# One pool of eight PSUM banks in place of four rings, and a new order of the steps

**Profile.** How to read it: one execution, slowest core, us unless ns; L and a number is a source line. 1 busy time by engine, 2 the same in 40 slices (tenths; PEclk the granted TensorE clock), 3 DMA queues, 4 the chain that set the end, 5 groups by cost and what they waited for, 6 DMA issues and landing times.

```text
span 541.9 us, 7913 instructions
## 1 busy us (share of the span) xinstructions
PE 435.5 (80%) x2653; PEld 209.1 (39%) x2653; DVE 417.9 (77%) x836; ACT 268.8 (50%) x552; POOL 117.6 (22%) x151
## 2 busy tenths in 40 slices
PE   1943156697899779877978999999779899999887
PEld 1513134344344225322433444663233333335265
DVE  6977868878898996999889877788696877373054
ACT  1620012243575514616614667666467366867773
POOL 7910211301211610400311011322110202020131
PEclk9975757888999998899979999999999999999999
DMA  6200000058138210000000470302840000000001
GB/s 160 62 1 0 0 1 0 1 129 195 28 97 195 61 39 2 1 0 1 2 1 0 106 172 2 74 2 70 185 98 1 2 0 2 1 2 21 0 2 59
DMA packets 30343, 24.03 MB, mean 44 GB/s; under 512 B 4832, under 2 KB 30048, under 8 KB 30304
## 3 DMA queue, kind: packets, MB, share of 16 engines
q1 hardware_dynamic: 29792, 23.46, 18.0%
q10 hardware_dynamic: 512, 0.07, 0.1%
HBM read 6.67 MB, written 4.19 MB: 20 GB/s over the span
## 4 chain that ended last, share of the span: by engine, by line
PE 52%; DVE 31%; ACT 6%; issue 5%; POOL 3%; DMA 2%; SPq 1%; ACTq 0%; DVEq 0%; POOLq 0%
PE bank L1056 47%; DVE mx L974 7%; DVE my L974 6%; PE bank L1063 3%; ACT probs L716 3%; DVE xn L809 2%; DVE drive L836 1%; DVE bst L800 1%; DVE qm L882 1%; POOL rstd L536 1%; DVE bscale L875 1%; POOL probs L588 1%; DVE qm L881 1%; PE bank L1145 1%; DVE bmax L874 1%
## 5 line engine op out<-in xcount | busy, mean ns | idle before, releaser
L716 ACT ACTIVATE probs<-bank 128x512 f32<-128x512 f32 (+1 forms) x304 | 162.2, 575 | 80.0 <-PE bank L1056 77.7
L974 DVE TENSOR_REDUCE mx<-bank 128x1 f32<-128x512 f32 (+3 forms) x216 | 134.2, 663 | 31.3 <-PE bank L1056 30.3
L1056 PE MATMUL bank<-Ks,Qs 120*128 120x512 f16 (+3 forms) x384 | 114.3, 338 | 24.7 <-DVE mx L974 12.7
L1056 PE MATMUL bank<-Qs,Ks 121*128 121x512 f16 (+3 forms) x384 | 102.4, 331 | 11.3 <-ACT probs L716 7.9
L588 POOL TENSOR_SCALAR_AFFINE_SELECT probs<-probs 128x512 f32<-128x512 f32 x64 | 45.5, 712 | 173.2 <-ACT probs L716 173.2
L1056 PE MATMUL bank<-probs,vaug 128*32 128x512 f32 (+3 forms) x768 | 81.6, 502 | 1.3 <-POOL probs L588 1.0
L1056 PEld LDWEIGHTS bank<-Ks,Qs 120*128 120x128 f16 x384 | 37.3, 98 | 84.0 <-DVE mx L974 44.1
L1056 PEld LDWEIGHTS bank<-Qs,Ks 121*128 121x128 f16 x384 | 31.8, 98 | 92.0 <-ACT probs L716 72.9
L974 DVE TENSOR_REDUCE my<-bank 128x1 f32<-128x384 f32 (+3 forms) x88 | 52.5, 639 | 3.4 <-PE bank L1056 2.4
L1056 PE MATMUL bank<-mask_qk,identb 128*128 128x128 bf16 x256 | 50.9, 225 | 0.0
L1063 PE MATMUL bank<-ident,xn 128*128 128x128 f32 x80 | 15.3, 322 | 29.7 <-DVE xn L809 15.1
(11 more groups left out here) (160 smaller groups left out, 635.6 us busy)
## 6 DMA issues: line engine op xcount, KB each, us to landing
Qs<-rsplit SPq DMA_DIRECT2D x48, 128.0 KB
Ks<-rsplit SPq DMA_DIRECT2D x48, 128.0 KB
split_scratch<-split SPq DMA_DIRECT2D x24, 128.0 KB, 2.4
Qs<-split_scratch SPq DMA_DIRECT2D x16, 96.0 KB
Ks<-split_scratch SPq DMA_DIRECT2D x16, 96.0 KB
out_dram<-x SPq DMA_DIRECT2D x4, 256.0 KB, 2.3
x<-L_attn_x_dram SPq DMA_DIRECT2D x2, 256.0 KB, 3.2
cossin<-rotary_dram SPq DMA_DIRECT2D x1, 512.0 KB, 3.9
```

Source lines behind the costliest of these rows:

```text
L716: nc.scalar.activation(probs[k % 2][:, h0:h0 + nh, 0:w], src, ACT.Exp, scale=SCALE).then_inc(s_exp, 1)
L974: nc.vector.tensor_reduce(dst, src, AX, ALU.max).then_inc(s_mx, 1)
L1056: return nc.tensor.matmul(o, l, r, start=start, stop=stop)
```

**Old kernel.**

| | before |
|---|---|
| median of 3 runs | 543.18 us (542.47 to 550.7) |
| the profiled execution | 543.68 us, its span 541.9 us |
| TensorE matmul (PE) busy | 435.5 us, 80% |
| TensorE weight load (PEld) busy | 209.1 us, 39% |
| VectorE (DVE) busy | 417.9 us, 77% |
| ScalarE (ACT) busy | 268.8 us, 50% |
| GpSimd (POOL) busy | 117.6 us, 22% |
| chain that ended last | PE 52%, DVE 31%, ACT 6%, issue 5% |
| mean granted TensorE clock | 0.934 of full speed |

**Task.**

```python
x = x + L0_attn(layernorm(x))   # in_proj to xs, z (256 each); conv of 3 over time; one sigmoid gate per time step;
                                # scan h = g*h + (1-g)*xs; out_proj of (h * silu(z) + D * xs)
x = x + L0_ffn(layernorm(x))    # gate/up/down (128-352-128), every linear on inputs and weights quantized to fp4 in blocks of 16
x = x + L1_attn(layernorm(x))   # below
x = x + L1_ffn(layernorm(x))    # ternary weights, rms-normed inputs, 128-512-128, exact gelu

# L1_attn: 16 heads of 8, rotary part of 32 shared by all heads, causal, T = 1024, batch 2
scores = einsum('bqhd,bkhd->bhqk', q, k) + einsum('bqr,bkr->bqk', q_rope, k_rope)[:, None]
w = softmax(where(causal, -inf, scores / sqrt(HD + D_R)))
out = einsum('bhqk,bkhd->bqhd', w, v).reshape(B, T, 128) @ W_o
```

**Patch.**

```diff
--- before.py
+++ after.py
@@ -57,21 +57,21 @@
 
 C = (0, 1)
 QUANT_PARTS = 5
-RINGS = dict(score=(0, 1), max=(2, 3), value=(4,), side=(5, 6, 7))
+RINGS = dict(score=range(8), max=range(8), value=range(8), side=range(8))
 TRACKS = {"m": ("mixer0",), "n": ("mixer1",), "w": ("weights",), "a": ("front", 0, 0), "b": ("front", 0, 1), "c": ("front", 1, 0),
           "d": ("front", 1, 1), "e": ("ternary", 0, 0), "f": ("ternary", 0, 1), "g": ("ternary", 1, 0), "h": ("ternary", 1, 1),
           "s": ("attend",), "v": ("weigh",), "x": ("maxima",), "o": ("outs",)}
 ORDER = (
-    "mmmmmmwmmmmmmmmmnnnmmmmmmmmmmmmmamabaabaaabbbbwabwbwwaanaaaaawwaaaaaaaaaaabbaabaaababbbbaaaaaaanbbbbbbbnbbbnnnnxxxxbxbxx"
-    "xxbxxbxxxxxxxxxxxxsssbxxsssxxssxssxbvsssxxbvssxxnbvssbvxsvssxbbssxxbsssxvosssvsnnsnvsvvsnsossxxnnxxnxxnnvsssssssxxxbsxnx"
-    "xvvssxxnssssxxvvnsnnssxxosssvssxxvsxsnsxxvvvxoxxoxxxxxxxxxxxxnssxxssxxcssxxscccsvcssndssvssossvssvessssssssccvssvssseeee"
-    "exvdvxvoxxxxxcxxxxxxxxxxxxxxxxxdcddssssdsdcssvcccsxxcsssvsssccssvssccsxssvssccxvssescccsssvscsccvvvoxxxxxxxxxxxxxxdexxxc"
-    "xcxxxxxxcxxcxssxxsxsxcsssxxsvscxsvcxxsscxxcxcccsxxsdscsvxxssvxxsssxsxxxsvssxxsxsssdvsdvssxsxssvddvsdddssvssxxssvssdssvsx"
-    "xssvssdxxssosddxssesvsdsxxsvdssddvssddvvxssxxossxdxsvssxosxsssdxxvssxdddxvvvoossxsxsxssxsexsxssvssdxsxvxssxdxvvvxxxoxdxx"
-    "sxsxsxsxdxxssdssddxvssesssvseesvsvvssffessdoxxvxxxxxssxxxsxssfexxxxvxxxxssxxxxxxxxsssxxexevvvxxsssossxxssvsxsxsosxxsvsxs"
-    "osgsvxssvsxsfsssxxsssvsssxvgsxsxvvvoxxxxxxxxxexxxeesxxssxsxsxssxxsvssxxvxsxssxxsesxsxvxssxgxvxxssxxxsssxsxsvsxsssxxfvssx"
-    "vssxxsxsvvssxvssfssvsxsxsxsxsvssfssvsossgxxsssvssssvxxsfvsvxxvoxxffxgxxxxxxxexfeefssffssfssvssgssvssssssvssvssssssssvsss"
-    "vssgvvvfgogoohgfghfhgggghggfhgghhhhhhhhhhhhh"
+    "mmmmmmmmmmmmmmmmmwmmmmmmmmmmmambaaabaaabbabbbbwwwwaawaaaaaaaaaaaaaaaabbaaaaaabwbbaabaaaaabbbbbbbbbbbxxxxxxbxxxxxxxxxxxbx"
+    "bbxxxxxssssbsbxxssssxvssxxxssxxvssvssbxxsvssxxsssssnnbvvsxxxssvsnbsbvvvsnnoosssxxsnsxxxsxvxxxssssbssbxnnnnbnnnvnssvssnnv"
+    "vbxsxxssssxsssoxxxxvsssvxsxxxxxvsvvoxxxxxxxxxnxxxxnxsssssssnnnnnxnxxvsssssvsnnxxsssvncsssssvssssxxccovssssvscsccocvvvxox"
+    "xxxxxxxxxxxxcxccxxxxxnxdxxxxxsssssssvdesssssvssssvsssssdddddccccvscccssssvscxccscsvsscccvvvccoxxxxxxxxxxxxxxxxxxxxxcdccc"
+    "xcxxxdscsssxxsxxcxxvcsxxxxxscsccssssxvsssscxxxcxvsxxssxxxxssvxxssssvsxxxssedxxvssvssxssxsxxxvvxsssxsvssvsssssseeeeoddddv"
+    "sssssevsssssdddxdvsvssssxddddvsssssvvsssdddssxxvssdsoxxvssxoxxxexxvdvovxddoxxxsssdsssdxssxssxxxvsssvssdxxxvvvdxxxoxdxxxx"
+    "xsssxxddxddsssssssxvsssdvsseevsssssvvsesesssoxxxxxxxxexvxssexxxxsxxexvsxxsxxxvvvxxxxxxxxxeeosssxxssxxxssvsssssvssssfxvss"
+    "ssfvsxxsssxxxxssvsssxvsxxovsvovoxxxxxxxxxxxxfxxxxssxssssxxxssvxxxssssvxxxssvxxssxxssssxxxsxxvsxxsssvxxxsssvxxssvssxssxsx"
+    "xvsxsssvvxxssssvxxxssssxggvssxssvssssssfvsssxvsosfvvvoxxxxxgxxxxffexxefeesssssssgsvssssvssssvsssssvssssfsvsssvssfeeevvvg"
+    "foffgfffogoggffghhhgggghggfghghhghhhhhhhhhhh"
 )
```

**Outcome.** Faster: a run takes 6.0% less time than it did.

The changed kernel took 511.07 us (median of 4 runs, 509.03 to 515.68), the kernel before 543.32 us. The ratio is 0.940 with a 95% interval of 0.934 to 0.947: 32 us faster, where 13 had been forecast.

A forecast was written before the change was run, and what follows sets the result against it. VectorE was taken to bound the kernel from 115 to 290 us, TensorE from 290 to 490, held up by small rings. Half of 25.6 us of short waits, 13 us, off 543.2 gave 530 us, range 518 to 543.

The forecast's parts named there:

- the small rings: TensorE's fills wait for banks behind maxima and exponentials, 25.6 us in short waits; half, 13 us, comes off.
- longer runs of scores and maxima: The merge over eight banks groups them, so a matrix product hides the tail of the one before; no figure of its own.
- 31.1 us: Idle time that can be had: VectorE's 18.0 us before 290 us and TensorE's 13.1 after, some of it true dependences.
- The head: First 115 us: side tracks already draw on all eight banks, only the step order is new; nothing put down.
- the tail: Last 52 us: a chain that banks hardly touch.
- The way to no gain: Scores behind long runs of maxima wait 0.68 us for a reduction, once in each of 16 units: 11 us come back.

The follow-up runs named there:

- four banks: The changed kernel, its new order kept, with a pool of four banks instead of eight: 593.99 us, ratio 1.092 to the kernel before.

**Why the gain came, and why the prediction fell short.**

The main cause: the new order of the steps is worth 30 us, and only with the pool of eight banks. The pool with the old order took 541.5 us, 0.4% less than before; the new order on the old rings took 617.1 us; both together take 511.1. The gain shows as less idle time of VectorE. Between the first and the last row maximum VectorE has about 300 us of work in every kernel measured; before the change it was idle there for 63.1 us, after it for 43.2, and this stretch gave 23.1 of the 28 us between the two profiled spans. Of the 19.9 us, 11.2 had stood before its reductions of maxima, behind TensorE's fills, and 6.8 before results of ScalarE.

Point by point:

- The only term of the sum was the small rings: of the 25.6 us that TensorE stood behind maxima and exponentials that still held their banks, half would come off the time. This step failed. With the pool alone the bank waits fell by 14.9 us, close to the 13 that the forecast took off, and the kernel gained 2. TensorE stood elsewhere instead: at the turn of a unit's maxima, which needs VectorE's last reduction, 20.8 us and not 4.0; VectorE was idle for 66.0 us among the maxima, no less than before. TensorE's clock was also granted a little less, which may have eaten 7 or 8 us, an estimate from two runs of the kernel before; how the missing gain divides between the two stays open. Moved waits alone are no bar to a gain, for in the changed kernel the turn's waits are 15.2 us.
- The larger failure is a term put at nothing: the new order was to put longer runs of scores and maxima together, so that one matmul hides the tail of another, and the sum has no figure for it. Under the pool the order is worth 541.5 - 511.1 = 30 us, nearly the whole gain. Longer runs are not the reason: with scores and maxima alternated again within every six steps, and so about as many runs as in the old order, the new order still took 518.8 us, and the old one, with as few runs as the new, took 551.9.
- From 290 to 490 us TensorE was said to bound the kernel, with 13.1 us idle, and with VectorE's 18.0 before that 31.1 us were all that could be had. The time came down by 32 us, but not by this path: among the maxima TensorE's own idle time went only from 40.4 to 37.6 us. The bound was read from the fuller engine. VectorE had 46.6 us idle in that stretch (200 - 153.4), and another list could take from these. A TensorE that is 93% busy did not prove to be the limit: its busy time in the maxima stretch fell by 20 us with nearly the same matmuls to do (2133 and 2117), since overlapped matmuls count once. With the pool alone it fell by 10 us there and the stretch was no shorter.
- The head, up to the first maximum, was given nothing and the tail called a chain that banks hardly touch. The head gave 4.5 us, and from the last maximum to the end it is 53.2 us before and 52.8 after: the tail was right.
- The way to no gain (scores waiting behind a burst of maxima that fills all banks) hardly occurs in the changed kernel, where scores wait 0.4 us for such reductions. With the pool and the old order it is there, 4.7 us.

That it got faster was forecast rightly, but for a reason that alone gives 2 us: that the direction came out is in good part luck.

What stays open is which feature of the new order feeds VectorE better. Taking only the attention tracks from the new order, or only the others, gave 587.3 and 585.9 us, slower than either order whole under the eight banks, so these runs don't tell what each half brings. From 240 to 340 us of the profile VectorE is busy for 93.3 us after and for 86.6 before, as the rows show (before, then after); which step moved there does it was not isolated.

```profile
240.00:290.00 50.00, 40.69 (x228) 17.93 (x228) 44.79 (x83) 20.70 (x51) 7.84 (x9) 0.93 0.00 1
290.00:340.00 50.00, 48.78 (x321) 20.66 (x320) 41.77 (x86) 34.91 (x70) 7.12 (x10) 1.00 0.32 76
```

```profile
240.00:290.00 50.00, 44.91 (x270) 21.00 (x266) 48.16 (x92) 24.37 (x53) 7.82 (x9) 0.93 0.07 18
290.00:340.00 50.00, 49.29 (x399) 25.72 (x392) 45.09 (x93) 34.98 (x82) 13.19 (x19) 1.00 0.35 79
```

**What to carry to other kernels.**

More buffers and a new order of the steps are one change and not two: the buffers gave 2 us with the old order, and the order cost 73 us with the old buffers. So judge buffers by the order that they allow, and merge anew after every change of them; an order mixed from the two was worse than both under the same eight banks. Before counting an engine's short waits as gain, look for the next place where it meets the same partner: if that partner is no earlier there, the waits only move. And where three engines share the work, look at the idle time of each one, not only at the fullest.

**What the runs showed of the hardware.**

The granted clock of TensorE changed with the order and the banks: over the stretch of the maxima it was 0.98 before, 0.97 with the change, 0.94 with the pool alone and 0.92 with the new order on the rings. Between the levels of 1.2 and 2.4 GHz these are means over the stretch. TensorE was idle in these stretches for 40.4, 37.6, 51.3 and 84.8 us. With the pool alone its stops behind readers of banks had fallen by 14.9 us and its waits at the turn of the maxima had grown by 16.8, with single ones of up to 4.0 us. The Trainium skill, in "TensorE: Matmul & The Clock Gate", section "Part 1: The HAM clock gate", says that a gate passes half of the clock or all of it by how busy TensorE has been recently. That more idle time went with a lower clock agrees roughly; with four banks it was 0.95 at 69.6 us idle, so the sum of the idle time does not settle it, and no run here isolates it.

A second point: the busy time of a group of matmuls is no fixed cost. The 768 matmuls of scores and maxima last 257 us before and 258 us after the change when their durations are added up (331 to 341 ns each), and yet they are busy for 217 us before and for 185 us after, since more of them overlap.

A third: three VectorE instructions of one quantization took 3.00, 2.78 and 3.63 us while GpSimd filled memory, and 0.18, 0.36 and 0.36 us with GpSimd idle. A reciprocal and a product of two tiles between them took 0.30 and 0.56 us either way. No run here moves the fill alone, so that it is the cause is a reading of the timelines.
